# Key loads of the last head group placed behind the late stores of query pieces on one DMA queue

### What is the reference?

```python
# x (1, 2048, 256), ctx (1, 1601, 256), mask (1, 1601); H = 16 heads of W = 16, D = 256
q = heads(layernorm(x) @ Wq.T + bq)
k = heads(ctx @ Wk.T + bk)
v = heads(ctx @ Wv.T + bv)
scores = einsum('bhqw,bhkw->bhqk', q, k) / sqrt(W) - 10000 * (1 - mask)
x = x + einsum('bhqk,bhkw->bhqw', softmax(scores), v)
x = x + experts(layernorm(x)); x = x + attention_1(layernorm(x), ctx); x = x + ffn(layernorm(x))
```

### Which lines change?

In the queue's program, `load_keys(3)`, the six loads of the last head group's keys, moves from directly behind `load_keys(2)` to behind the six late stores and `place(0)`, and ahead of the waits for these stores to land. Nothing else changes.

```diff
@@ -387,13 +387,13 @@
             for j in range(FIRST_Q + 2, EARLY):
                 stored(j)
             load_keys(2)
-            load_keys(3)
             BEFORE_ROWS = EARLY + DC
             for j in range(EARLY, BEFORE_ROWS):
                 store_piece(j)
             place(0)
             for j in range(BEFORE_ROWS, len(PIECES)):
                 store_piece(j)
+            load_keys(3)
             for j in range(EARLY, len(PIECES)):
                 stored(j)
             place(1)
```

### Where does the old version spend its time?

One profiled execution on the slowest core, in us unless ns is written; L12 is line 12 of the kernel. 1 busy time (PEld: TensorE's weight loads), 2 busy tenths in 40 slices (PEclk: granted clock), 3 DMA queues, 4 the chain that ended last, 5 costly groups with the idle time before them and its releaser, 6 DMA issues. The chain is left out here.

```text
span 1371.1 us, 21365 instructions
## 1 busy us (share of the span) xinstructions
PE 1254.0 (91%) x8155; PEld 704.5 (51%) x8156; DVE 822.5 (60%) x1701; ACT 692.7 (51%) x949; POOL 117.9 (9%) x127
## 2 busy tenths in 40 slices
PE   6979999999999999999699999799999977999646
PEld 3534444444444444443355655577777755788415
DVE  4867999999999999990565542111111145322597
ACT  4326777777777777779310011122222214455495
POOL 3300000000000000000000073000000054000200
PEclk9887999999999999999799999899999997999879
DMA  6490000000000000000810021445445244000001
GB/s 202 82 201 29 13 13 13 13 14 13 14 14 13 13 13 14 2 1 2 313 66 1 0 81 43 159 136 172 164 136 172 90 72 62 1 0 1 20 0 62
DMA packets 55887, 83.36 MB, mean 61 GB/s; under 512 B 8829, under 2 KB 35453, under 8 KB 55294
## 3 DMA queue, kind: packets, MB, share of 16 engines
q1 hardware_dynamic: 51660, 73.05, 17.4%
q0 software_dynamic: 3072, 8.39, 3.2%
q10 hardware_dynamic: 1074, 0.79, 0.2%
HBM read 57.23 MB, written 24.25 MB: 59 GB/s over the span
## 5 line engine op out<-in xcount | busy, mean ns | idle before, releaser
L749 DVE TENSOR_REDUCE max_part<-ring 128x1 f32<-128x512 f32 x768 | 479.0, 684 | 41.8 <-PE ring L503 40.0
L714 ACT ACTIVATE probs<-scores 128x1024 f32<-128x1024 f32 (+1 forms) x416 | 421.2, 1026 | 105.0 <-PE scores L535 95.2
L535 PE MATMUL scores<-q_aug,k_aug 52*128 52x512 f32 (+1 forms) x832 | 291.5, 459 | 8.9 <-DVE parts L729 8.0
L503 PE MATMUL ring<-k_aug,q_aug 50*128 50x512 f32 x768 | 282.9, 457 | 3.6 <-DVE k_aug L743 1.9
L549 PE MATMUL acc<-probs,values 128*32 128x256 f32 (+1 forms) x3328 | 267.5, 394 | 2.4 <-ACT acc_sb L702 0.4
L503 PEld LDWEIGHTS ring<-k_aug,q_aug 50*128 50x128 f32 x768 | 120.2, 188 | 166.8 <-DVE max_part L749 126.1
L1552 DVE TENSOR_TENSOR ehidden<-esilu,egu 128x320 f32<-128x320 f32 x64 | 31.2, 488 | 205.6 <-ACT esilu L1515 205.6
L1456 PE MATMUL egu<-slot_rowsT,ew 128*128 128x320 f32 x512 | 143.1, 438 | 2.6 <-DMA ew<-in_ew 2.6
L549 PEld LDWEIGHTS acc<-probs,values 128*32 128x32 f32 (+1 forms) x3328 | 66.5, 108 | 133.2 <-issue 82.9
L535 PEld LDWEIGHTS scores<-q_aug,k_aug 52*128 52x128 f32 (+1 forms) x832 | 116.5, 183 | 27.7 <-ACT probs L714 13.3
L1078 PE MATMUL gu<-tokT,sw_sb 128*128 128x512 f32 x256 | 119.4, 611 | 4.4 <-DVE hidden L1170 4.3
(11 more groups left out here) (252 smaller groups left out, 1234.7 us busy)
## 6 DMA issues: line engine op xcount, KB each, us to landing
ew<-in_ew SPq DMA_DIRECT2D x48, 512.0 KB, 4.7
q_aug<-q_parts SPq DMA_DIRECT2D x90, 64.0 KB, 2.3
slots_in<-zeros SPq DMA_DIRECT2D x4, 1280.0 KB, 15.2
q_parts<-parts SPq DMA_DIRECT2D x8, 512.0 KB, 12.6
slot_rows<-slots_in SPq DMA_DIRECT2D x32, 128.0 KB, 4.1
slots_out<-y_sb SPq DMA_DIRECT2D x32, 128.0 KB, 1.8
k_aug<-k_parts SPq DMA_DIRECT2D x18, 200.1 KB, 8.2
k_parts<-parts SPq DMA_DIRECT2D x6, 512.0 KB, 5.7
```

What stands on the lines that cost most here:

```text
L503: last = pe.matmul(b[:, :], q_aug[at:at + ROWS_MASKED, slot, pair, qt * P:(qt + 1) * P], k_aug[at:at + ROWS_MASKED, HG // 2 * g + pair, k ...
L535: last = pe.matmul(scores[pair][0:rows, par, :], k_aug[at:at + ROWS_ALL, HG // 2 * g + pair, t * P:t * P + rows], q_aug[at:at + ROWS_ALL, ...
L714: act.activation(probs[slot][0:rows, 2 * pair:2 * pair + 2, :], scores[pair][0:rows, :, :], ACT.Exp, scale=SCORE_SCALE).then_inc(score_fre ...
L749: dve.tensor_reduce(part[:, qt, 2 * pair + par, k:k + 1], b[:, :], AX.X, ALU.max).then_inc(ring_free, 1)
```

### What were the times without the change?

| | |
|---|---|
| time, median of 3 runs | 1369.22 us (1366.15 to 1372.34) |
| profiled execution | 1372.92 us, span 1371.1 us, mean granted clock 0.95 |
| TensorE matmuls busy | 1254.0 us, 91% of the span |
| VectorE busy | 822.5 us, 60% |
| ScalarE busy | 692.7 us, 51% |
| six key loads of one head group | 200.1 KB each |
| TensorE busy from 32 to 36 us | 2.65 us; granted clock from 40 to 48 us 0.50, from 52 us 1.00 |
| TensorE busy from 92 to 98 us | 1.55 us; granted clock from 96 to 118 us 0.50, from 120 us 1.00 |

### Did it help?

Change in run time: -0.61%.

The changed kernel takes 1363.09 us (median, 1358.83 to 1382.67); the kernel before, run beside it, takes 1372.28 us. The ratio is 0.9939, with a 95% interval of 0.9925 to 0.9952: 0.61% or 8.4 us faster (6.6 to 10.3). The extremes and medians hold some disturbed runs, which the ratio leaves out, so differences are taken from ratios. The profiled execution took 1361.13 us, of which the span from its first to its last instruction is 1358.1 us.

The account below looks back on a forecast made before the run. Ahead of step 0 TensorE was taken as bound by a buffer, and the buffer by the queue. An earlier start (6 us) plus clock kept (8 us) summed to 14 us, giving 1356 us, range 1350 to 1366.

Parts of the forecast that it names:

- clock term: Behind step 0's start: 8 us went to half clock after the stall, most of it expected back.
- The main cause: Ahead of step 0: first late store behind twelve key loads; moving half begins step 0 near 95.4 us, 6 us earlier.
- the buffer alone: Ahead of step 0: TensorE is bound by a buffer and the buffer by the queue; stall 7.95 us.
- The step that failed: At step 0's start: with a gap of about 2 us the clock holds, 14 us in sum; chance 6 in 10.
- its other branch: At step 0's start: the clock falls as before, and the gain is 6 us instead of 14.
- its way to no gain: Behind the stall: the clock falls again and stays low for longer than before, eating the 6 us, at 1371 us.
- The side conditions: Beside step 0: moved loads, issued about 95, land by about 107; next placing due past 120 us; later steps unaffected.

### Why was the prediction right in its direction and range, and too large in its clock term?

The prediction was 1356 us, in a range of 1350 to 1366, with 0.73 for a gain of over 0.5%. Its sum had two terms: 6 us, as step 0, the first of the attention's 16 steps, would begin earlier, and 8 us, as TensorE would keep its full clock behind a shorter wait. Measured were 1363.09 us and a ratio of 0.9939, a gain of 8.4 us where the sum had said 14. The kernel before was 3.1 us slower beside the changed one (1372.28 us) than in the three runs that the prediction started from (1369.22), so the gain, and not the time, is what to compare.

**The main cause, as predicted: the last group's key loads stood ahead of what step 0 waits for.** In the kernel before, ScalarE could not write the sixth late query piece until the first late store had left its buffer, at 99.67 us, because twelve key loads were ahead of that store on the queue. With six of them moved away that store lands at about 91.4 us (the prediction had estimated 90; nothing hung on the difference), ScalarE takes the piece at 93.27 us (93.2 was predicted), and step 0 begins at 95.47 instead of 101.50 us (95.4 was predicted). This term of 6 us is most of the 8.4 us measured.

The Trainium skill ("DMA: Bandwidth & Descriptors", section "Two DMAs through the same engine are not ordered") says that within one queue of one DMA engine the descriptors, the single pieces of the transfers, start in order but are pipelined. The traces are in line with this: with the six loads gone from ahead of the late stores, the median from the issue of such a store to its landing, the last number of these rows, fell from 14.1 us before to 5.8 after.

```profile
q_parts<-parts SPq DMA_DIRECT2D x6, 512.0 KB, 14.1
```

```profile
q_parts<-parts SPq DMA_DIRECT2D x6, 512.0 KB, 5.8
```

**Missed in the account, without harm to the sum: the placing.** The prediction told the story with the buffer alone. The row maxima of step 0 are placed, that is written in beside the queries, by the same queue, and were behind the same loads. With the six loads put between the first two late stores and the placing, ScalarE took its piece at once, but TensorE then waited 4.52 us for the placing, and the kernel was as slow as before (ratio 1.0006, 0.9981 to 1.0031). Its wait was 3.4 us shorter than the 7.95 us of the kernel before; in the traced execution a longer half clock took that back. So freeing the buffer without moving the placing brought no gain that could be measured; the change moved both. The four later stores could stay behind the loads: with that order the gap ahead of step 0 was 1.82 us, like the changed kernel's 1.81.

**The step that failed: that the clock would hold across a gap of 2 us.** The prediction gave this 6 chances in 10 and took 8 us back from it; its other branch, that the clock falls as before, would have said 6 us. The profile before held such a case, TensorE busy for 2.65 of the 4 us from 32 us on and half clock from 40 to 48 us; the prediction named it and gave it too little weight. The cost of the half clock was priced about right: with TensorE kept at full clock by matmuls whose result nobody reads, step 0 came to the placing of the maxima for step 1 in 28.55 us with two extra calls in it and 27.7 us with one, so by extrapolation 26.8 us with none, against 33.9 in the kernel before, some 7 us of cost. But it was not given back. In the changed kernel the granted clock is 0.50 again from 96 to about 109 us, the way to the placing takes 32.1 us, and 1.8 of the 7 us are won. These 1.8 us have their own reason: of the 23.6 us at half clock in the kernel before some 6 lay inside the wait and cost nothing, which leaves 17.8 behind the start of step 0, and the changed kernel has 13.7; at some 0.4 us for each, the price read from the five traces in which the clock fell, 4 us less are worth 1.6. 6.0 + 1.8 = 7.8 us is what the profiled executions show at the placing for step 1, and 7.7 us what is left of it at the end of this attention.

That the idle TensorE and not the transfers brings the clock down was shown by filling the idle time with matmuls that nobody reads. With the whole wait and the first waits for ScalarE behind it filled, the granted clock stayed at 1.00 from 92 to 130 us in both kernels, the transfers being the same; in the kernel before with a filling that ended 2.84 us early it fell again. Whether the changed kernel's gap of 1.81 us is enough without the waits for ScalarE behind it is open. The Trainium skill ("TensorE: Matmul & The Clock Gate", Part 1, "What's actually happening") says that a gate sets the array's clock by how busy the engine has been recently, and knows two levels only. The traces agree: the clock goes between 1.00 and 0.50, 2.4 and 1.2 GHz, and falls after TensorE has stood idle.

**The 1.8 us is one draw, not a constant.** With the same gap of 1.8 us, but the six loads ahead of the last four late stores, the profiled execution stood at half clock for 23.6 us instead of 13.7, and needed 37.1 us from the start to the placing. The 33.9 us of the kernel before come from one traced execution too. So the clock's share of the gain can be zero or negative in a single execution, and that 7.8 us from two traces lie so near to the 8.4 us over all runs is partly luck. The prediction had named this as its way to no gain, a clock that stays low for longer and eats the 6 us. The kernel with the placing behind the loads shows it whole: its step 0 began at 96.85 us, 4.7 us earlier than before, and it took 37.8 us to the placing, so only 0.8 us was left there. How the half clock's length is spread over all runs was not measured.

**The side conditions held.** The moved loads, issued from 95.54 us on, were through before 108 us, beside step 0; the next placing on the queue came at 127.57 us, and the later steps did not grow: the placings stay 34.8 us and less apart, as before.

### What carries over to other kernels?

On an in-order queue, put what the next step waits for ahead of bulk loads that are due much later, and look for every such item: here a buffer's release and a small placing stood behind the same 1.2 MB, and freeing the buffer alone gave no gain that could be measured. A stall of TensorE has a second price behind it, the half clock; don't count it as won when the stall only shrinks, since behind a gap of 1.8 us the clock fell as behind one of 8 us. If the gap can't be closed, matmuls whose result is thrown away, fitted into it, kept the full clock in the one execution that was traced (ratio to the kernel before 0.9919, 0.9895 to 0.9943, against 0.9939, 0.9925 to 0.9952, without them; the intervals overlap, so a gain in time from them is not shown).

### What did the runs show of the hardware that I had not expected?

- The granted clock fell behind an idle time of TensorE of 1.81 us, with shorter waits behind it (busy 1.25 of the 2 us from 96 us on), and then stayed at half for 13.7 us in one execution and 23.6 us in another kernel with the same gap (1.82 us), though TensorE was marked busy without a break from 98 us on in both. The length did not follow the gap: 13.7 us at half clock behind 2.84 us of idle time, 27.4 us behind 4.52, 23.6 us with 7.95. By the traces in which it fell, each microsecond of it that lay behind the start of step 0 cost about 0.4 us, and what lay inside the stall cost nothing. The Trainium skill ("TensorE: Matmul & The Clock Gate", Part 1, "What's actually happening") tells of the number of slow matmuls at a kernel's start that it differs between runs of one kernel; here a like spread is seen in the middle of an execution, between kernels with the same gap.
- The 200 KB key loads, 16 partitions each, moved at about 130 GB/s while they had the transfer engines to themselves, and the 512 KB stores at about 400, with the engines equally busy. So by these rates 1.2 MB of such loads cost what about 3.7 MB of the stores would, an estimate. The rates are the last number of these rows, of the kernel before, ahead of and behind the landing of the last key load:

```profile
88.00:92.00 4.00, 4.00 (x12) 1.35 (x10) 3.53 (x7) 1.06 (x2) 0.00 (x0) 1.00 1.05 133
...
98.00:100.00 2.00, 0.00 (x0) 0.00 (x0) 0.00 (x0) 0.33 (x1) 0.00 (x0) 0.50 1.05 406
```
